# Decay layer of a graph kernel: sum rearranged by parts, and the decoding divided differently between two engines

## The diff under test

The sum of (power t - power t+1) times features is summed by parts: each decoded power goes into TensorE once, as it is, and is multiplied with the difference of the features of two neighbouring blocks. There are 27 such steps a half in place of 26, the first with the negated first block and the last with the last block alone. VectorE's subtraction of weights, and its semaphore, are gone. VectorE forms the differences of the features before it splits them into three bf16 parts. Of the four chunks of each code VectorE now decodes two (384 and 512 elements, two instructions) and ScalarE two (768 elements in place of 1152). The adding of the bias moves from the end of each chunk's split to the time of the first half's steps 15 and 18.

```diff
--- before.py
+++ after.py
@@ -222,13 +222,25 @@

         SPL_W = 3 * D // 2
         own, late_codes = 3 * REGION, REGION + 896
-        spl_at = {10: own, 7: own + 288, 3: 768, 0: 1152, 23: own + 576, 16: own + 864, 20: own + 1248, 13: late_codes}
-        assert 9 * D == 576 and 3 * SPL_W == 288 and 1248 + 288 <= REGION and 1152 + 288 <= REGION
+        spl_at = {11: own, 7: own + 192, 4: 768, 0: 1056, 24: own + 576, 17: own + 864, 20: own + 1152, 13: late_codes}
+        assert 9 * D == 576 and SPL_W == 96 and 1152 + 4 * SPL_W <= REGION and 1056 + 4 * SPL_W <= REGION

         def split_of(j, cnt=1):

             first = max(b for b in spl_at if b <= j)
             return words(spl_at[first] + (j - first) * SPL_W, cnt * SPL_W).bitcast(BF16).rearrange("p (j c) -> p j c", c=3 * D)
+
+
+        def steps_between(m):
+
+            done = [range(k * HB + s0, k * HB + s0 + cnt) for k in range(2) for s0, cnt in CHUNKS][:m + 1]
+            have = {-1, NB}.union(*done)
+            ready = [j for j in range(NB + 1) if {j - 1, j} <= have and (j in done[-1] or j - 1 in done[-1])]
+            assert ready == list(range(ready[0], ready[-1] + 1))
+            return ready[0], len(ready)
+
+        def step_at(m):
+            return words(own + 1344 if m < NC else late_codes + 384, 4 * D).rearrange("p (j c) -> p j c", c=D)

 
         counts = [words(late_codes + 256 * n, 256).bitcast(U8) for n in range(3)]
@@ -360,7 +372,6 @@
         el = [sem(f"codes_loaded_{part}") for part in ("early", "late")]
         fa = sem("decoded_by_act")
         fv = sem("decoded_by_vector")
-        w_rdy = sem("weights_ready")
         w_used = sem("weights_used")
         c5 = sem("decay_sum_in_sbuf")
         o5 = sem("decay_out")
@@ -411,10 +422,7 @@
                     eng.wait_ge(prod, 7 * NC + 3)
                 return
             half, t = divmod(v, CODES)
-            if t < NB:
-                eng.wait_ge(w_used, half * PAIRS + t // 2 + 1)
-            else:
-                eng.wait_ge(w_rdy, (half + 1) * NB)
+            eng.wait_ge(w_used, half * PAIRS + min(t // 2, PAIRS - 1) + 1)

         @block.sync
         def _(sp):
@@ -492,7 +500,7 @@
             load_rows(3, 0)
             for e in range(2):
                 sp.wait_ge(fa, CODES if e else FIRST_CODES)
-                sp.wait_ge(fv, CODES if e else FIRST_CODES)
+                sp.wait_ge(fv, 2 * (CODES if e else FIRST_CODES))
                 load_codes(1, e)

             sp.wait_ge(y5, 4)
@@ -741,29 +749,32 @@
                         blocks(T1), second_half + first_half,
                         chunks_ready(x1_rdy, 0) if m == 0 else {}, between)

-            splits_at = {1: 5, 4: 7, 11: 8}
+            splits_at = {0: 5, 3: 7, 10: 8}

             def neighbours(half, t):

                 if not half and t in splits_at:
                     pe.wait_ge(spl_rdy, splits_at[t])
-                if t == 1:
+                if t == 0:
                     pe.wait_ge(y_rdy, 8 * NC + 1 + half)
                     pe.wait_ge(y4, 2 * NC + 1 + half)
                     pe.wait_ge(c4, 2 * NC + 1)
                     pe.wait_ge(a4, 2 * NC + 1)
-                pe.wait_ge(w_rdy, half * NB + t)
+                u = half * CODES + t
+                pe.wait_ge(fa, u + 1)
+                pe.wait_ge(fv, 2 * u + 2)
                 for n, bank in enumerate(HALF_BANKS[half]):
                     pe.matmul(banks[:, bank, 0:QUARTER], split_of(NB - t)[:, 0, 0:2 * D],
-                              wt[(half * CODES + t - 1) % WEIGHT_RING][:, n * QUARTER:(n + 1) * QUARTER], start=(t == 1), stop=False)
-
-            def low_parts(half, t):
+                              wt[u % WEIGHT_RING][:, n * QUARTER:(n + 1) * QUARTER], start=(t == 0), stop=False)
+
+            def low_parts(half, steps):

                 for n, bank in enumerate(HALF_BANKS[half]):
-                    for u in range(2):
-                        last = pe.matmul(banks[u * D:(u + 1) * D, bank, 0:QUARTER], split_of(NB - (t + u))[:, 0, 2 * D:3 * D],
-                                         wt[(half * CODES + t + u - 1) % WEIGHT_RING][:, n * QUARTER:(n + 1) * QUARTER],
-                                         start=False, stop=(t + u >= NB - 1))
+                    for t in steps:
+                        side = t % 2
+                        last = pe.matmul(banks[side * D:(side + 1) * D, bank, 0:QUARTER], split_of(NB - t)[:, 0, 2 * D:3 * D],
+                                         wt[(half * CODES + t) % WEIGHT_RING][:, n * QUARTER:(n + 1) * QUARTER],
+                                         start=False, stop=(t >= CODES - 2))
                 last.then_inc(w_used, 1)

             def out5(half):
@@ -777,13 +788,14 @@
                 last.then_inc(o5, 1)

             for half in range(2):
-                for t in range(1, CODES, 2):
-                    neighbours(half, t)
-                    neighbours(half, t + 1)
-                    low_parts(half, t)
-                    if half == 0 and t == 1:
+                for t in range(0, NB, 2):
+                    steps = range(t, t + 2 if t + 2 < NB else CODES)
+                    for step in steps:
+                        neighbours(half, step)
+                    low_parts(half, steps)
+                    if half == 0 and t == 0:
                         sum4(2 * NC - 1, NC - 1)
-                    if half == 1 and t == 5:
+                    if half == 1 and t == 4:
                         out5(0)
             out5(1)

@@ -986,7 +998,7 @@
                 act.wait_ge(el[e], 64 * (half + 1))
                 ring_free(act, u)
                 to = wt[u % WEIGHT_RING].bitcast(U16)
-                act.activation(to[:, 0:9 * P].rearrange("p (c w) -> p c w", c=3), code_narrow[e][:, :, at, :], ACT.Relu,
+                act.activation(to[:, 0:6 * P].rearrange("p (c w) -> p c w", c=2), code_narrow[e][:, 0:2, at, :], ACT.Relu,
                                bias=cols[:, 11:12] if t else base_bias, scale=128.0 if t else -128.0).then_inc(fa, 1)

             def sums5(half):
@@ -1014,7 +1026,7 @@
                 if u == 5:
                     act.wait_ge(ve, 4 * NC)
                     root(CHUNKS[-1][1])
-                if half and t == 2:
+                if half and t == 3:
                     sums5(0)
                 if half and t == 16:
                     act.wait_ge(ve, 4 * NC + 1)
@@ -1355,21 +1367,8 @@
                 ring_free(dve, u)
                 to = wt[u % WEIGHT_RING].bitcast(U16)
                 scale, offset = (128.0, DECODE) if t else (-128.0, DECODE_BASE)
+                dve.tensor_scalar(to[:, 6 * P:9 * P], code_narrow[e][:, 2, at, :], scale, offset, ALU.mult, ALU.add).then_inc(fv, 1)
                 dve.tensor_scalar(to[:, 9 * P:HB * P], code_wide[e][:, at, :], scale, offset, ALU.mult, ALU.add).then_inc(fv, 1)
-
-            def weights(u):
-
-                half, t = divmod(u, CODES)
-                if u + 2 < 2 * CODES:
-                    decode(u + 2)
-                if t == 0:
-                    return
-                dve.wait_ge(fa, u + 1)
-                dve.wait_ge(fv, u + 1)
-                if half * NB + t > 1:
-                    dve.wait_ge(w_rdy, half * NB + t - 1)
-                w = wt[(u - 1) % WEIGHT_RING]
-                dve.tensor_tensor(w, w, wt[u % WEIGHT_RING], ALU.subtract).then_inc(w_rdy, 1)

             for m in range(2 * NC):
                 k, c = divmod(m, NC)
@@ -1382,8 +1381,6 @@
                 if m == 2 * NC - 1:
                     for u in range(3):
                         decode(u)
-                    weights(1)
-                    weights(2)

                 dve.wait_ge(t4, m + 1)
                 chain(dve.tensor_tensor(by_block(x2), by_block(x2), const("b2").unsqueeze(1).to_broadcast([P, cnt, D]), ALU.add))
@@ -1395,24 +1392,32 @@
                 dve.sem_inc(y4, 1)
                 chain(stats_of(x2, 0, cnt))
                 for _ in norm_parts(by_block(x2), by_block(x2), (2 * NC + m) * LN_STEPS, cnt, 2 * NC + m):
-                    for u in itertools.islice(early, 1):
-                        weights(u)
-                x2, parts4 = by_block(x2), split_of(k * HB + s0, cnt)
+                    for u in itertools.islice(early, 2):
+                        decode(u)
                 if m == NC:
                     for n in range(LATE_STAGES):
                         dve.wait_ge(st_done[n], stored_from(n, JOBS * PAIRS))
-                chain(dve.tensor_copy(parts4[:, :, 0:D], x2))
-                chain(dve.tensor_tensor(x2, x2, parts4[:, :, 0:D], ALU.subtract))
-                for u in itertools.islice(early, 1):
-                    weights(u)
-                chain(dve.tensor_copy(parts4[:, :, D:2 * D], x2))
-                dve.tensor_tensor(parts4[:, :, 2 * D:3 * D], x2, parts4[:, :, D:2 * D], ALU.subtract).then_inc(spl_rdy, 1)
-                dve.wait_ge(spl_rdy, m + 1)
-                for u in itertools.islice(early, 1):
```

(40 more changed lines are left out.)

## The program it belongs to

```python
x = _layernorm(x + _L0_gnn_ref(x, adj, ...))
x = _layernorm(x + _L1_gnn_ref(x, ..., adj, ...))
x = _layernorm(x + _L2_gnn_ref(x, adj, L2_gnn_weight, L2_gnn_bias))
x = _layernorm(x + _L3_gnn_ref(x, adj, L3_gnn_weight, L3_gnn_bias))

def _L2_gnn_ref(input, adj, weight, bias):      # MAX_NEIGH = 100, DECAY = 0.5
    support = input @ weight
    mask = (adj != 0).astype(support.dtype)
    rank = jnp.cumsum(mask, axis=1)
    deg = rank[:, -1:]
    k = jnp.minimum(deg, float(MAX_NEIGH))
    pos = rank - (deg - k)
    w = mask * jnp.where(pos > 0, DECAY ** (k - pos), 0.0)
    out = w @ support + bias
    return out
```

## The kernel as it stood

| what | value |
|---|---|
| median of 3 runs | 782.87 us (782.83 to 784.52) |
| the profiled execution's own time | 784.85 us |
| its span in the profile | 783.0 us |
| mean granted TensorE clock (1 is 2.4 GHz) | 0.936 |
| busy: TensorE / VectorE / ScalarE / GpSimd | 646.7 / 613.8 / 336.8 / 148.1 us |
| chain of waits, by engine | PE 39%, DVE 36%, DMA 10%, issue 6%, ACT 6% |
| decay layer's matmuls, first and last start | 433.6 and 531.5 us |

### Profiler output for the unedited kernel

One profiled execution on the slowest core, in us unless ns is written; L12 is line 12 of the kernel. 1 busy time (PEld: TensorE's weight loads), 2 busy tenths in 40 slices (PEclk: granted clock), 3 DMA queues, 4 the chain that ended last, 5 costly groups with the idle time before them and its releaser, 6 DMA issues.

```text
span 783.0 us, 9941 instructions
## 1 busy us (share of the span) xinstructions
PE 646.7 (83%) x3456; PEld 272.9 (35%) x3456; DVE 613.8 (78%) x1268; ACT 336.8 (43%) x380; POOL 148.1 (19%) x130
## 2 busy tenths in 40 slices
PE   5589597889989997899999677773599999998770
PEld 5234233334434443345444322322422233232230
DVE  0749999988887888769636787896687888889867
ACT  0100000036666555456434677660365555555352
POOL 0000000000000000000000000000088888776640
PEclk9979888999989999899999899996799999999995
DMA  8999991199945997352999994000005577554001
GB/s 308 404 404 403 405 405 53 30 360 407 407 179 195 410 409 283 125 220 103 371 403 408 409 409 173 1 1 5 1 0 209 185 305 291 190 218 175 0 1 46
DMA packets 67952, 182.29 MB, mean 233 GB/s; under 512 B 4539, under 2 KB 18811, under 8 KB 67835
## 3 DMA queue, kind: packets, MB, share of 16 engines
q1 hardware_dynamic: 51772, 170.12, 56.0%
q10 hardware_dynamic: 16128, 11.51, 4.5%
HBM read 169.26 MB, written 12.35 MB: 232 GB/s over the span
## 4 chain that ended last, share of the span: by engine, by line
PE 39%; DVE 36%; DMA 10%; issue 6%; ACT 6%; ACTq 1%; POOL 1%; SPq 0%; DVEq 0%; POOLq 0%
DVE banks L1270 11%; PE banks L632 11%; PE banks L800 9%; DMA slots<-a_blocks 7%; PE banks L842 5%; DVE slots L1372 4%; DVE work L1320 4%; PE banks L843 4%; PE banks L757 2%; PE banks L764 2%; ACT work L952 2%; ACT cst L952 2%; DMA codes<-work 2%; DVE slots L1637 1%; PE banks L615 1%
## 5 line engine op out<-in xcount | busy, mean ns | idle before, releaser
L632 PE MATMUL banks<-slots,work 128*64 128x384 f32 (+1 forms) x1664 | 319.8, 537 | 33.7 <-POOLq L580 22.7
L603 POOL TENSOR_TENSOR slots<-slots 128x512 f32<-128x512 f32 (+1 forms) x126 | 147.9, 1201 | 609.3 <-DVE slots L1637 609.1
L632 PEld LDWEIGHTS banks<-slots,work 128*64 128x64 f32 x1664 | 119.5, 142 | 201.5 <-issue 171.3
L1320 DVE SCALAR_TENSOR_TENSOR work<-slots,work 128x384 uint8<-128x384 f32 (+1 forms) x205 | 121.0, 590 | 23.3 <-ACT cst L952 5.9
L1071 ACT ACTIVATE slots<-banks,cols 128x1024 f32<-128x1024 f32 (+1 forms) x91 | 95.5, 1052 | 88.7 <-PE banks L843 71.8
L1270 DVE SCALAR_TENSOR_TENSOR banks<-slots,banks 128x768 f32<-128x768 f32 (+1 forms) x96 | 98.7, 1028 | 3.3
L800 PE MATMUL banks<-slots,work 128*64 128x512 f32 (+1 forms) x364 | 93.2, 592 | 1.4 <-POOL slots L603 1.4
L933 ACT COPY work<-banks 128x384 f32<-128x384 f32 (+1 forms) x32 | 16.2, 505 | 145.1 <-PE banks L632 138.7
L952 ACT ACTIVATE work<-work,cols 128x768 uint8<-128x768 uint8 (+1 forms) x60 | 60.1, 1002 | 42.7 <-DVE work L1320 28.4
L989 ACT ACTIVATE slots<-slots,cols 128x1152 uint16<-128x1152 uint8 x54 | 64.8, 1247 | 27.2 <-PE banks L764 27.2
L1637 DVE SCALAR_TENSOR_TENSOR slots<-slots,banks 128x1024 f32<-128x1024 f32 (+1 forms) x63 | 71.3, 1139 | 6.3 <-ACT slots L1071 5.5
(11 more groups left out here) (182 smaller groups left out, 512.2 us busy)
## 6 DMA issues: line engine op xcount, KB each, us to landing
slots<-a_blocks SPq DMA_DIRECT2D x73, 1664.0 KB, 19.9
slots<-a_blocks SPq DMA_DIRECT2D x4, 6656.0 KB, 19.7
slots<-codes SPq DMA_DIRECT2D x6, 672.0 KB, 15.2
codes<-work ACTq DMA_DIRECT2D x41, 96.0 KB, 5.5
slots<-codes SPq DMA_DIRECT2D x6, 624.0 KB, 11.3
codes<-cst ACTq DMA_DIRECT2D x37, 96.0 KB, 6.3
slots<-a_blocks SPq DMA_DIRECT2D x1, 3328.0 KB, 12.0
codes<-work ACTq DMA_DIRECT2D x19, 128.0 KB, 1.7
```

Source lines behind the costliest of these rows:

```text
L603: pool.tensor_tensor(s, s, a6(t % 2, 2 * h + u, cnt), ALU.mult).then_inc(mul_p, 1)
L632: last = pe.matmul(banks[side * D:(side + 1) * D, c % 2, 0:cnt * P], operand[:, order[at], :], a_slot[:, s0:s0 + cnt, order[at], :], start ...
L1320: dve.scalar_tensor_tensor(split(counts[pair % 3][:, u * w:(u + 1) * w], cnt), a_slot[:, s0:s0 + cnt, NB - 1 - (2 * i + u), :], 0.0, split ...
```

## Measured

The kernel now needs 3.0% less time.

The changed kernel takes 759.53 us (median of 4; 756.73 to 761.55) against 782.85 us (median of 4; 782.31 to 784.52): ratio 0.9701, 95% interval 0.9677 to 0.9724, or 23.3 us less. Its profiled execution took 759.15 us, with a span of 757.3 us.

A forecast was written before the change was run, and what follows sets the result against it. TensorE was to bound the decay layer at 2.35 us for two steps, about 31.6 us a half; with the second half held by its codes until 471 us, the layer ends near 507 us, 25 us earlier: 758 us, range 751 to 767.

The forecast's parts named there:

- VectorE's load named as what filled the loop: Decay layer before, 453 to 485 us: two subtractions and two decodings make 2.9 us of VectorE in 3.23 us for two steps.
- TensorE's need of 2.35 us for two steps: Decay layer after: eight wide matmuls at 1.51 us and eight narrow at 0.84 us make TensorE the bound.
- The last group of three steps: End of each half of the decay layer: about 3.4 us after twelve pairs of steps.
- The second half, with the first half's output matmuls: Decay layer's second half: 31.6 us of steps and 3 us for the first half's output matmuls.
- The second half held back by its codes: Between the halves: the second half's first codes land near 471 us, so it can't start much earlier.
- The end of the layer: Decay layer's second half ends near 507 us, where it ended at 531.9; what follows moves with it, 25 us less.
- TensorE's start: Start of the decay layer's first half: TensorE begins at about 432 us.
- The first half: Decay layer's first half, with the layer before's last sums and the wait for VectorE: ends near 471 us.
- The wait for VectorE's norm: First half: TensorE waits some 5 us while VectorE does the last chunk's norm and decodes only between its parts.
- ScalarE's part: Decoding in the decay layer: scaled with the elements, 0.9 us a step, 1.8 us for two, below TensorE's need.
- The way to the other side: Decay layer: bunched decodings and code transfers starve TensorE, two steps again take 3.2 us, about 787 us; slower given 0.03.

## Review

### Why the prediction was right, and where a step of it missed

The forecast was 758 us in 751 to 767 us; 759.53 us was measured, against 782.85 us before. The sum held, but one step of the reasoning did not.

**The main cause.** The change removed a subtraction of 1.02 us a step, which VectorE did between decoding and matmul. Before, from 453 to 485 us, two steps took 3.23 us; after, they take 2.34 us, TensorE's own time for its matmuls, and TensorE is busy for 27.10 of 27.10 us from 441.0 to 468.1 us. The layer took 98.3 us before and takes 77.3 us after, 21.0 of the 23.3 us by which the medians differ. In the two profiles its end came 25.6 us earlier (531.9 to 506.3 us) and the rest takes 251 us in both. The part of this that is not in the layer, 4.6 us, is in good part a difference between executions: matmuls of the layer before start at 405.1 us in the profile before and at 401.2 us after, but at 402.5 us in two other profiles with the code of the kernel before up to there.

**What failed: VectorE's load named as what filled the loop.** The prediction spoke of a loop of VectorE and TensorE, but accounted for its 3.23 us by VectorE alone: two subtractions and two decodings, 2.9 us. These durations overlap (a decoding starts 0.08 us before the subtraction ahead of it ends in the trace), so VectorE worked only 2.63 us and then stood idle for 0.60 us, waiting for a ring buffer. The period was a ring through two engines: subtraction 1.03, matmuls 0.88 and 0.84, buffer free, decoding 0.42, next subtraction. The proof is the kernel before with VectorE decoding one code ahead instead of two: the same work, 15.0 us less (784.25 to 769.26 us), two steps in 2.54 us. So more than half of what the change gained (23.3 us) can be had without removing a subtraction.

**Where the load did count.** In the second half VectorE also normalises the first half's results. From the end of the first half's output matmuls to the end of the layer it took 33.7 us before, 31.1 us with the decoding one code ahead and 25.0 us after the change, with one step more. With the decoding one ahead VectorE was busy for 21.34 of 22.00 us there (488 to 510 us), so there no freer buffer could help, only less work in that stretch. Of the 9.6 us by which the changed layer is shorter than the one with the decoding one ahead (86.9 to 77.3 us), 6.1 us lie in this stretch. In the steady stretch, too, VectorE's own 2.54 us for two steps no longer stands above TensorE's 2.34 us.

The sum came out right all the same because it priced the state after by TensorE alone, and didn't need the right reason for the state before.

The Trainium skill, "Perfetto Trace Analysis", section "Optimization Strategy", says that the same gap repeating on the engine that should be saturated can mean that there isn't room for the next tile: "buffer count, tile sizes". The trace of the kernel before agrees, with 0.60 us once in two steps; here not the number of buffers was changed but how early each is asked for.

**What held, term by term.**
- TensorE's need of 2.35 us for two steps: 2.34 us. That it is the bound was tested by leaving out the narrow matmuls (with the codes loaded first): 742.29 against 756.04 us. The last group of three steps was put at 3.4 us and took 3.8 (502.55 to 506.30 us).
- The second half, with the first half's output matmuls, was put at 34.6 us and took 35.1 us (471.2 to 506.3).
- The second half held back by its codes until about 471 us: they landed at 470.0 us, TensorE had been idle for 3.1 us and began at 471.2. With the codes issued ahead of 5 MB of block loads the wait vanished, and the kernel took 756.04 us. The Trainium skill, "DMA: Bandwidth & Descriptors", section "Queues, rings and completion order", says that each DMA engine consumes the descriptors of a ring in order; the run agrees with it, as the order of issue alone moved the start of the second half from 471.2 to 468.55 us.
- The end of the layer: 507 us forecast, 506.3 us measured.

**What was mis-sized, and cancelled.** TensorE's start was put at 432 us and came at 429.0 us. No waiting for decoded codes was saved there: TensorE goes from the matmuls of the layer before into this one without a gap in both profiles. The profile before, from which the forecast started, was itself some 2.6 us late at that point. The first half, put at an end of 471 us, ended at 468.1 us. Neither showed at the end of the layer, because the codes held the second half: the early start only bought the wait of 3.1 us. That their landing didn't move with the start fits a queue without a gap (408 GB/s from 441.0 to 468.1 us and 420 GB/s from there to 471.2) and the 470.1 us in the changed kernel with ScalarE decoding three chunks again, but no run moved the start alone. The wait for VectorE's norm was put at 5 us; TensorE was idle for 3.4 us and then ran its first matmuls at a lower granted clock (0.59 from 437 to 443 us, of which 437 to 441 us at 0.50, the 1.2 GHz level): eight wide matmuls took 2.43 us there and 1.51 us later. The first half as a whole took 39.1 us, where the forecast had 39, so the 5 us covered both, though only the wait was named.

**The new division of the decoding.** ScalarE's part fell from 1.25 to 0.93 us a step; the forecast had 0.9, for which it gave scaling with the elements as its reason, but that comes to 0.83. But with ScalarE back at three chunks the changed kernel took 759.73 us, the same time; and in the kernel before, the new division alone costs 12.2 us (795.52 us). The gain belongs to the sum by parts.

**The way to the other side**, 787 us by bunched decodings and late codes, did not come about: TensorE waited for VectorE once in the first half, for 3.4 us, and for the codes once, for 3.1 us. It isn't far away, though: with ScalarE decoding three chunks as before and 1.2 us of idle subtraction added to VectorE in each step the changed kernel took 785.15 us.

### What to carry to other kernels

When a producer and a consumer share a ring of buffers, follow the chain until it closes on itself, and look on the engine that seems to bound it for a short idle time that returns each turn: if it is there, asking for a buffer one step later may give much of what removing work gives; here it was 15.0 of 23.3 us. Ask this for each stretch by itself: the same engine stood in a ring in one half of this layer and was bound by its load in part of the other. Add durations only after looking at start times, as neighbours on one engine overlap. And price the state after by its new bound, then look for what else must have arrived by the earlier time; here that was a transfer that nobody had waited for before.

### What the runs showed that was not expected

- Less look-ahead was faster: with six buffers, decoding two ahead asked for a buffer that TensorE was still reading, and one ahead took 15.0 us off.
- ScalarE can need more time for two steps (2.50 us) than TensorE (2.34 us) and cost nothing that the time shows (759.73 against 759.53 us) in a layer of 27 steps a half; the lead won during 3.05 us of other matmuls and the wait for a transfer are enough to cover the difference.
- VectorE's decoding from bytes costs 356 ns for 384 elements and 420 ns for 512, so it doesn't scale with the elements; the forecast had scaled it to 320 ns.
